# Four layers of attention around a scan on one core: ScalarE's table loads, filler matmuls and five rules of the order

## The chip, the cores and the metric

The kernel runs on one core of a Trainium2 chip. The metric is the device time of one execution in microseconds (us), the median of three runs.

## What is computed

Four layers run one after the other on a batch of 2, with T = 256 tokens of width 128, and a context of 512 tokens. Layer 0 is a decoder block (self attention with a distance bias, cross attention, a gated feed-forward net). Layer 1 is cross attention with 8 heads, then a scan over the 256 tokens. Layer 2 is self attention, cross attention and a feed-forward net, layer 3 is cross attention. Every attention here has 16 heads but that of layer 1. Cut to what matters:

```python
# layer 1, after its attention
xn = _layernorm(x, g2, beta2)
U = (xn @ W_in.T + b_in) @ Bmat
def step(s, u_t):
    s = jax.nn.silu(s @ A.T) + u_t
    return (s, s)
_, states = jax.lax.scan(step, zeros, U.transpose(1, 0, 2))
x = residual + einsum('tbs,sh->bth', states, Cmat) + mod
# every attention
scores = einsum('bhqd,bhkd->bhqk', q, k) * scale
out = einsum('bhqk,bhkd->bhqd', softmax(scores), v)
```

## The kernel before

**Units and groups.** Six attentions for two batches make twelve units, numbered 0 to 11 (attention `u // 2`, batch `u % 2`). Units 0 and 1 are the self attention of layer 0, 2 and 3 its cross attention, 4 and 5 the attention of layer 1 (8 heads, so two groups of 4 heads; all others have four groups), then comes the scan, then 6 and 7 (self attention of layer 2, with a triangle multiplied in by GpSimd), 8 and 9, and 10 and 11. Groups are numbered through the program: unit 4 has groups 16 and 17, unit 5 has 18 and 19.

**What one group does.** TensorE makes scores with the queries on the partitions (`scores`, L842, eight tiles of 128 x 512 for 512 keys) in one of three PSUM banks, the ring. VectorE takes each tile's row maximum (L1278) and frees the bank. After the last tile VectorE splits the maxima in two bf16 parts (L1286, L1288), TensorE transposes them (`shift`), and ScalarE copies them out. For the first group of most units ("direct", L855) the copy goes straight into two rows of `q_pack` (L1122, about 1 us); for the others it goes to `shift_t` and a DMA writes it into `q_pack`. Only then can TensorE make the scores again with the keys on the partitions and the maxima subtracted (`step`, L878, one for each 128 keys, into `st_ps`), ScalarE takes exp (L1111), and TensorE multiplies with the values (`values`, L915, into `o_ps`). After the group's last values ScalarE drains `o_ps` (`drain`, L1117), TensorE transposes (`finish`, L967), and VectorE divides. Steps are numbered through the program: 48 to 55 are those of unit 4, 56 to 63 those of unit 5.

**The chain of a unit.** After a unit's last `finish` comes its chain (`chain`, L151): output projection, residual, one to three norms (`stats`, `pow` on GpSimd at L1497, `norm`, `nT` at L825), a feed-forward net where there is one (`glu` L1028, `relu`, `ffout` L1045; `tokd` is a norm's scale and bias on VectorE), and at its end the query of unit u+2 (`qproj` L1007, `qsplit`, and `qload`, six DMAs issued by SyncE at L738). Unit u+2 can't make scores before they have landed. The keys of later units (`kproj` L1007, `krest` L1514 on GpSimd, `ksplit`, `kload` L777) and values (`vproj` L1018) lie between.

**The order.** `schedule` (L345) lays all these items in one list, `SCHED`, by a greedy planner: `needs` (L218) says what must have come before what, `parts` (L183) what each costs, and of the items that are free the one with the least cost is next. Every engine runs its part of every item in that one order, so an item moved in the list moves on every engine. A line in `needs` is a rule of the list, whether or not the data asks for it.

**Filler.** `dense` (L925) puts matmuls whose result nobody reads into `st_ps`. They are issued after each scores tile of the first group of the units in `BETWEEN` = (4, 5, 8, 10) (one each), after the shift of that group (three), and while units 8 and 10 wait for their queries (`WHILE_WRITTEN`). `keep_clock` does the same around the scan.

**Tables.** ScalarE's Exp and Tanh share one table set, Silu is in another; Copy, Identity and Relu are in both. The compiler puts a load (ACT_TABLE_LOAD) in front of the first activation that needs another set. The scan's 255 Silu activations are at L1224.

## Time and profile before

| | us |
|---|---|
| median of 3 runs | 621.46 |
| lowest, highest | 621.20, 622.25 |
| the profiled execution's own time | 627.03 |
| its span, first to last instruction | 625.2 |

In the span TensorE is busy for 549.7 us (88%), VectorE for 308.9 (49%), ScalarE for 266.4 (43%) and GpSimd for 123.8 (20%). Times in rows count from the start of the span. A row of the timeline gives start, length, engine, line, operation, output and inputs, and how often it follows on itself; in brackets stands how long the engine was idle before, and what it waited for. PE is TensorE, ACT ScalarE, DVE VectorE, POOL GpSimd, SPq the DMA queue of SyncE. The scan runs from 247.4 to 383 us.

### The profile page before, as it was taken

What the parts mean: (1) busy time and instruction counts of PE and PEld (TensorE: products, weight loads), DVE (VectorE), ACT (ScalarE), POOL (GpSimd) and SP (SyncE); (2) the same over time, 40 slices, a digit from 0 to 9 for tenths busy, and PEclk for the clock granted to TensorE, in tenths of its full rate; (3) what the DMA queues carried; (4) which work ended last, traced back from release to release, by engine and by line L of the source; (5) the groups of instructions that cost most, each with busy time, mean ns of one, the idle gap of its engine ahead of it and who ended that gap; (6) DMA issues with size and microseconds to landing.
All of it is one profiled execution on the core that took longest, in us unless ns stands there. A gap on an engine that the chain in (4) does not pass through costs nothing.

```text
span 625.2 us, 10448 instructions
## 1 busy us (share of the span) xinstructions
PE 549.7 (88%) x3946; PEld 287.8 (46%) x3946; DVE 308.9 (49%) x810; ACT 266.4 (43%) x578; POOL 123.8 (20%) x123
## 2 busy tenths in 40 slices
PE   4899888999988788999999999878888899799884
PEld 3665543346455243555555555544433334244332
DVE  4846488876267532000000000667577894577772
ACT  1246545564433353333333332255615557046553
POOL 9314500011020105910000000035711002010000
PEclk9999998999888988999999998679998999979997
DMA  5711310000220110000000000230140010200000
GB/s 152 290 52 41 79 53 25 2 2 2 77 51 0 43 35 0 2 1 0 1 2 1 0 1 0 78 79 3 18 86 22 15 19 1 43 1 21 7 11 10
DMA packets 41473, 20.78 MB, mean 33 GB/s; under 512 B 19462, under 2 KB 40511, under 8 KB 41280
## 3 DMA queue, kind: packets, MB, share of 16 engines
q1 hardware_dynamic: 38550, 15.42, 10.2%
q10 hardware_dynamic: 2872, 4.68, 2.1%
q8 instruction: 32, 0.52, 0.4%
q14 instruction: 19, 0.16, 0.1%
HBM read 6.54 MB, written 0.79 MB: 12 GB/s over the span
## 4 chain that ended last, share of the span: by engine, by line
PE 56%; DVE 22%; issue 6%; DMA 6%; ACT 5%; SPq 3%; POOL 1%; DVEq 0%; ACTq 0%; POOLq 0%
PE st_ps L923 13%; DVE rowmax L1278 13%; PE st_ps L942 8%; PE st_ps L878 6%; PE o_ps L915 5%; PE ring L842 5%; PE ring L1007 2%; PE ring L819 2%; SPq L738 2%; ACT probs_e L1111 2%; PE ring L1018 2%; DMA z_scratch<-attn 2%; DMA q_pack<-qp 2%; DVE shift_p L1286 1%; PE ring L967 1%
## 5 line engine op out<-in xcount | busy, mean ns | idle before, releaser
L1278 DVE TENSOR_REDUCE rowmax<-ring 128x1 f32<-128x512 f32 (+1 forms) x288 | 183.5, 683 | 37.0 <-PE ring L842 27.4
L1111 ACT ACTIVATE probs_e<-st_ps 128x1024 f32<-128x1024 f32 x144 | 144.7, 1024 | 93.9 <-PE st_ps L878 78.0
L923 PE MATMUL st_ps<-dist_sb,idb_sb 128*128 128x512 bf16 x268 | 104.4, 397 | 0.0
L1224 ACT ACTIVATE w_sb<-st_ps 64x2 f32<-64x2 f32 x255 | 42.1, 165 | 92.2 <-PE st_ps L942 92.1
L842 PE MATMUL ring<-k_odd,q_pack 96*128 96x256 bf16 (+1 forms) x224 | 64.0, 341 | 14.6 <-issue 4.8
L942 PEld LDWEIGHTS st_ps<-w_sb 64*64 64x64 f32 x508 | 47.7, 131 | 59.2 <-ACT w_sb L1224 59.2
L942 PE MATMUL st_ps<-w_sb 64*64 64x2 f32 x508 | 69.4, 204 | 0.4 <-ACT w_sb L1224 0.4
L1458 DVE TENSOR_TENSOR w_sb<-w_sb 64x512 f32<-64x512 f32 x1 | 0.7, 682 | 135.5 <-ACT w_sb L1224 135.5
L1497 POOL TENSOR_TENSOR rs<-ve,half 128x2 f32<-128x2 f32 x20 | 14.1, 704 | 263.7 <-DVE ve L1349 199.5
L878 PE MATMUL st_ps<-q_pack,k_odd 128*128 128x256 bf16 x320 | 54.8, 285 | 3.0 <-ACT probs_e L1111 2.2
L842 PE MATMUL ring<-k_even,q_pack 96*128 96x512 bf16 x128 | 46.4, 389 | 5.6 <-DVE rowmax L1278 3.6
L1514 POOL TENSOR_TENSOR kf<-kf,kp 128x512 f32<-128x512 f32 x8 | 9.3, 1158 | 176.4 <-ACT kf L1159 176.2
L842 PEld LDWEIGHTS ring<-k_odd,q_pack 96*128 96x128 bf16 x224 | 21.3, 103 | 46.0 <-DVE rowmax L1278 21.2
L915 PE MATMUL o_ps<-probs_e,v_even 128*16 128x256 f32 x512 | 41.6, 402 | 0.3
L878 PEld LDWEIGHTS st_ps<-q_pack,k_odd 128*128 128x128 bf16 x320 | 29.7, 101 | 24.9 <-issue 9.0
L1297 DVE RECIPROCAL rden<-ring 128x8 f32<-128x8 f32 x44 | 8.9, 203 | 61.9 <-PE ring L967 61.8
L878 PE MATMUL st_ps<-q_pack,k_even 128*128 128x256 bf16 x256 | 38.7, 277 | 0.5 <-ACT probs_e L1111 0.5
L878 PEld LDWEIGHTS st_ps<-q_pack,k_even 128*128 128x128 bf16 x256 | 22.1, 98 | 20.3 <-issue 11.0
L915 PE MATMUL o_ps<-probs_e,v_odd 128*16 128x256 f32 (+1 forms) x384 | 28.9, 385 | 0.6
L923 PEld LDWEIGHTS st_ps<-dist_sb,idb_sb 128*128 128x128 bf16 x268 | 26.0, 97 | 6.3 <-issue 2.0
L1122 ACT ACTIVATE q_pack<-ring 2x1024 bf16<-2x1024 bf16 x9 | 9.1, 1011 | 42.4 <-PE ring L855 42.4
L930 PE MATMUL st_ps<-dist_sb,idb_sb 128*128 128x512 bf16 x84 | 26.2, 402 | 0.0
(188 smaller groups left out, 662.3 us busy)
## 6 DMA issues: line engine op xcount, KB each, us to landing
q_pack<-qp SPq DMA_DIRECT2D x72, 64.0 KB, 2.0
k_even<-kp SPq DMA_DIRECT2D x24, 128.0 KB
k_odd<-kp SPq DMA_DIRECT2D x24, 128.0 KB, 2.4
w_sb<-in_w ACTq DMA_DIRECT2D x1, 2048.0 KB
k_odd<-kp SPq DMA_DIRECT2D x18, 64.0 KB
tok_sb<-in_toks ACTq DMA_DIRECT2D x1, 832.0 KB, 7.2
q_pack<-shift_t SPq DMA_DIRECT2D x35, 4.0 KB
ctxT_sb<-in_ctx_t SPq DMA_DIRECT2D x1, 512.0 KB, 6.3
```

What stands on the lines that cost most here:

```text
L738: sp.dma_start(q_term(u, n)[:, 0:HEADS[layer] * T].rearrange("p (h t) -> p h t", t=T), qp[b][:, Q_TERM[n], :]).then_inc(q_landed[u], 16)
L819: pe.matmul(dst[:, i * 128:(i + 1) * 128], ones_row[:, :], row_sb[:, ROW[name], :], start=(i == 0), stop=False, skip_group_check=True)
L842: last = nc.tensor.matmul(to, q_rows(u, 0, rows_n)[:, h * T + qt * 128:h * T + (qt + 1) * 128], k_rows(u, 0, rows_n)[:, h * n_keys:(h + 1) ...
L878: last = nc.tensor.matmul(to, k_rows(u, 0, rows_n)[:, h * n_keys + kt * 128:h * n_keys + (kt + 1) * 128], q_rows(u, 0, rows_n)[:, h * T:(h ...
L915: last = nc.tensor.matmul(o_ps[32 * j:32 * j + wide, 0:T], v[:, kt, heads_of(gi)[j], :], e[:, j * T:(j + 1) * T], start=(kt == 0), stop=(k ...
L923: nc.tensor.matmul(st_ps[1][:, 0:512], idb_sb[:, :], dist_sb[:, :, :].rearrange("p t k -> p (t k)"), start=True, stop=True)
L930: nc.tensor.matmul(st_ps[steps % 2][:, 0:512], idb_sb[:, :], dist_sb[:, :, :].rearrange("p t k -> p (t k)"), start=True, stop=True)
L942: nc.tensor.matmul(scan_ps[:, (t - 1) * B:t * B], W("at", S_STATE), G[:, t - 1, :], start=False, stop=(t == T - 1), skip_group_check=True) ...
L1111: nc.scalar.activation(probs_e[n % 3][:, :], st_ps[n % 2][:, :], ACT.Exp, scale=exp_scale(STEPS[n][0])).then_inc(exp_done, 1)
L1224: nc.scalar.activation(G[:, t, :], scan_ps[:, (t - 1) * B:t * B], ACT.Silu).then_inc(scan_g, 1)
L1278: nc.vector.tensor_reduce(rowmax[gi % 2][:, qt, j0:j0 + n], src[:, :].rearrange("p (h k) -> p h k", h=n), AX_X, ALU.max)\
L1497: nc.gpsimd.tensor_tensor(rs[b][:, :], ve[b][:, :], half[:, 0:QT], ALU.pow).then_inc(chain_s[b], 1)
```

## The change

One activation of a single element with Silu is put behind the drain of unit 5's last group, and one with Exp behind the scan; the compiler's loads move to them. The three filler matmuls after a shift are left out in all four places (those after each scores tile stay). And `needs` gets five rules. For u = 0, 2, 6 and 8, the second step of unit u+1 has to wait in the list for the drain of unit u's last group. And the `finish` of unit 9's third group has to wait for `tokd` of unit 8.

```diff
--- before.py
+++ after.py
@@ -313,6 +313,10 @@
     for f in range(4):
         line([("glu", 3, f)], ("ffout", 2))
     line([("relu", 9)], ("ffout", 8))
+
+    for u in (0, 2, 6, 8):
+        line([("step", STEP_AT[(GROUP_AT[(u + 1, 0)], 1)])], ("drain", last_group(u)))
+    line([("tokd", 8, "b"), ("finish", GROUP_AT[(9, 2)])])
     line([("win", 4)], ("ffout", 3))
     line([("win", 5)], ("uproj", 4))
 
@@ -432,7 +436,7 @@
         BANK[_i] = (_k, _uses[_k])
         _uses[_k] += 1
 
-STEPS_AHEAD = {item: sum(i[0] == "step" for i in SCHED[:n]) for n, item in enumerate(SCHED) if item[0] in ("scores", "dense", "shift")}
+STEPS_AHEAD = {item: sum(i[0] == "step" for i in SCHED[:n]) for n, item in enumerate(SCHED) if item[0] in ("scores", "dense")}
 IN_CHAIN = {"stats", "pow", "norm", "tokd", "zadd", "outmul"}
 CHAIN = {}
 _n = [0] * B
@@ -529,6 +533,7 @@
         rs = [sb(f"rs{b}", [128, QT]) for b in range(B)]
         half = sb("half", [128, 8])
         q_scale = sb("q_scale", [128, 1])
+        table = sb("table", [128, 2])
         half_b = sb("half_b", [128, 4])
         cstats = sb("cstats", [128, 8, 6])
         cmv = sb("cmv", [128, 8, 2])
@@ -953,8 +958,6 @@
                     dense(WHILE_WRITTEN[item[1:]], STEPS_AHEAD[item])
                 elif kind == "shift":
                     shift(item[1])
-                    if GROUPS[item[1]][1] == 0 and GROUPS[item[1]][0] in BETWEEN:
-                        dense(3, STEPS_AHEAD[item])
                 elif kind == "step":
                     step(item[1])
                 elif kind == "values":
@@ -1115,6 +1118,9 @@
                     if gi >= 2:
                         filled(act, ("finish", gi - 2))
                     nc.scalar.activation(o_sb[gi % 2][:, :], o_ps[:, 0:T], ACT.Copy).then_inc(o_taken, 1)
+                    if gi == GROUP_AT[(5, 1)]:
+
+                        nc.scalar.activation(table[:, 0:1], half_b[:, 0:1], ACT.Silu)
                 elif kind == "shift":
                     gi = item[1]
                     src = filled(act, item)
@@ -1222,6 +1228,8 @@
                         if t >= 2:
                             act.wait_ge(scan_h, t - 1)
                         nc.scalar.activation(G[:, t, :], scan_ps[:, (t - 1) * B:t * B], ACT.Silu).then_inc(scan_g, 1)
+
+                    nc.scalar.activation(table[:, 1:2], half_b[:, 0:1], ACT.Exp)
                 elif kind == "mod1":
                     src = filled(act, item)
                     nc.scalar.activation(pmean[:, :], src[0:P_PROG, 0:B], ACT.Copy).then_inc(free(item), 1)
```

The planner lays a new list. It differs in five stretches: from unit 0's end to unit 1's end; from unit 2's end to unit 5's first group, the largest; around unit 6's end; at unit 8's end; and in the last steps of unit 9. What stands in it at three places:

**TensorE, unit 4's first group.** L842 are scores tiles, L930 (L935 after) filler, L855 (L860) the direct shift, L878 (L883) steps, L1028 (L1031) `glu` of unit 3. Before:

```order
L825 MATMUL ring<-id_sb,nrm 128x128 x2
L842 MATMUL ring<-k_odd,q_pack 128x512
L855 MATMUL ring<-idb_sb,shift_p 2x128 x8
L930 MATMUL st_ps<-dist_sb,idb_sb 128x512 x3
L1028 MATMUL ring<-XT,w_sb 128x256 x4
L878 MATMUL st_ps<-q_pack,k_odd 128x256 x8
L842 MATMUL ring<-k_odd,q_pack 128x512
L1028 MATMUL ring<-XT,w_sb 128x256 x2
L878 MATMUL st_ps<-q_pack,k_odd 128x256 x4
L1028 MATMUL ring<-XT,w_sb 128x256 x2
L842 MATMUL ring<-k_odd,q_pack 128x512
L915 MATMUL o_ps<-probs_e,v_odd 32x256 x4
```

After:

```order
L847 MATMUL ring<-k_odd,q_pack 128x512 x2
L860 MATMUL ring<-idb_sb,shift_p 2x128 x8
L847 MATMUL ring<-k_odd,q_pack 128x512
L883 MATMUL st_ps<-q_pack,k_odd 128x256 x8
L847 MATMUL ring<-k_odd,q_pack 128x512 x3
L883 MATMUL st_ps<-q_pack,k_odd 128x256 x4
L830 MATMUL ring<-id_sb,nrm 128x128 x2
L847 MATMUL ring<-k_odd,q_pack 128x512
L920 MATMUL o_ps<-probs_e,v_odd 32x256 x4
L847 MATMUL ring<-k_odd,q_pack 128x512
L1031 MATMUL ring<-XT,w_sb 128x256 x4
L864 MATMUL ring<-idb_sb,shift_p 8x128 x2
```

The filler behind the shift is gone, the steps stand right behind one scores tile, and unit 3's `glu` has gone from between shift and steps to behind the tiles of group 17. Further up, `kproj` of unit 8 stood before the first tile and now stands in unit 4's last steps, and three tiles now stand ahead of unit 3's last `finish`.

**TensorE, from unit 4's last steps to the first tiles of unit 5.** L825 (L830) with nrm is `nT`, L1007 (L1010) from XT the query of unit 5. Before:

```order
L825 MATMUL ring<-id_sb,nrm 128x128 x2
L878 MATMUL st_ps<-q_pack,k_odd 128x256 x4
L1007 MATMUL ring<-XT,w_sb 128x256
L915 MATMUL o_ps<-probs_e,v_odd 32x256 x4
L878 MATMUL st_ps<-q_pack,k_odd 128x256 x4
L915 MATMUL o_ps<-probs_e,v_odd 32x256 x12
L967 MATMUL ring<-id_sb,o_sb 128x128 x2
L825 MATMUL ring<-id_sb,attn 128x128 x2
L1007 MATMUL ring<-ctxT_sb,w_sb 128x512
L819 MATMUL ring<-row_sb,ones_row 128x128 x2
L983 MATMUL ring<-w_sb,z 128x128 x2
L842 MATMUL ring<-k_odd,q_pack 128x512
```

After:

```order
L920 MATMUL o_ps<-probs_e,v_odd 32x256 x4
L883 MATMUL st_ps<-q_pack,k_odd 128x256 x4
L920 MATMUL o_ps<-probs_e,v_odd 32x256 x12
L830 MATMUL ring<-id_sb,nrm 128x128 x2
L970 MATMUL ring<-id_sb,o_sb 128x128 x2
L1010 MATMUL ring<-XT,w_sb 128x256
L830 MATMUL ring<-id_sb,attn 128x128 x2
L824 MATMUL ring<-row_sb,ones_row 128x128 x2
L986 MATMUL ring<-w_sb,z 128x128 x2
L1010 MATMUL ring<-ctxT_sb,w_sb 128x512
L830 MATMUL ring<-id_sb,nrm 128x128 x2
L847 MATMUL ring<-k_odd,q_pack 128x512
```

Unit 5's query was made ahead of unit 4's last values; now it stands behind them, and unit 4's own norm transposes stand ahead of unit 5's first tile.

**GpSimd, the last groups of unit 7.** L1514 (L1522) is `krest` of unit 11, L1497 (L1505) `pow` of unit 6, probs_m is the triangle. Before:

```order
L1551 TENSOR_SCALAR cn<-ctx_sb,crs 128x128 x4
L1530 TENSOR_TENSOR probs_m<-probs_e,tri_sb 128x512 x4
L1514 TENSOR_TENSOR kf<-kf,kp 128x512
L1497 TENSOR_TENSOR rs<-ve,half 128x2
L1530 TENSOR_TENSOR probs_m<-probs_e,tri_sb 128x512
```

After:

```order
L1559 TENSOR_SCALAR cn<-ctx_sb,crs 128x128 x4
L1538 TENSOR_TENSOR probs_m<-probs_e,tri_sb 128x512 x5
L1505 TENSOR_TENSOR rs<-ve,half 128x2
L1522 TENSOR_TENSOR kf<-kf,kp 128x512
L1538 TENSOR_TENSOR probs_m<-probs_e,tri_sb 128x512
```

`pow` went ahead of `krest`, and a triangle ahead of it.

## Rows read from the trace of the kernel before

**Rows 1.** The page: TensorE's busy time, and the chain that ended last, by engine.

```profile
PE 549.7 (88%) x3946; PEld 287.8 (46%) x3946; DVE 308.9 (49%) x810; ACT 266.4 (43%) x578; POOL 123.8 (20%) x123
...
PE 56%; DVE 22%; issue 6%; DMA 6%; ACT 5%; SPq 3%; POOL 1%; DVEq 0%; ACTq 0%; POOLq 0%
```

**Rows 2.** Busy time by stretch: start:end, us, PE, PEld, DVE, ACT, POOL, PEclk, DMA.

```profile
180.40:185.00 4.60, 4.55 (x19) 3.46 (x20) 1.12 (x3) 1.48 (x2) 0.00 (x0) 0.63 0.48 114
...
547.50:552.00 4.50, 4.46 (x19) 2.37 (x20) 3.19 (x7) 1.01 (x1) 1.45 (x2) 0.50 0.01 2
```

**Rows 3.** Timeline around the scan: the two table loads and their neighbours.

```profile
238.38 0.38 ACT L1130 ACTIVATE z<-ring 128x256 f32<-128x256 f32 x1 [1.72 <-PE ring L825]
...
247.44 1.28 ACT L1224 ACT_TABLE_LOAD   x1
...
247.52 1.04 PE L937 MATMUL st_ps<-w_sb 64*64 64x512 f32 x2 [0.21 <-issue]
...
248.74 0.17 ACT L1224 ACTIVATE w_sb<-st_ps 64x2 f32<-64x2 f32 x1
...
388.61 0.38 ACT L1139 ACTIVATE XT<-ring 128x256 f32<-128x256 f32 x1 [5.63 <-PE ring L825]
...
409.46 1.28 ACT L1111 ACT_TABLE_LOAD   x1
...
410.99 1.94 ACT L1111 ACTIVATE probs_e<-st_ps 128x1024 f32<-128x1024 f32 x2 [0.25 <-PE st_ps L878]
```

**Rows 4.** Timeline of the direct shift in unit 8, then in unit 10.

```profile
466.55 1.01 ACT L1122 ACTIVATE q_pack<-ring 2x1024 bf16<-2x1024 bf16 x1 [9.56 <-PE ring L855]
...
467.84 1.04 PE L878 MATMUL st_ps<-q_pack,k_even 128*128 128x256 bf16 x8
...
548.48 1.46 PE L930 MATMUL st_ps<-dist_sb,idb_sb 128*128 128x512 bf16 x3
...
548.59 1.01 ACT L1122 ACTIVATE q_pack<-ring 2x1024 bf16<-2x1024 bf16 x1 [15.31 <-PE ring L855]
...
551.01 1.91 PE L878 MATMUL st_ps<-q_pack,k_odd 128*128 128x256 bf16 x8
```

**Rows 5.** Timeline from unit 3's last values to unit 4's first steps.

```profile
167.16 1.81 PE L915 MATMUL o_ps<-probs_e,v_even 128*16 128x256 f32 x24
...
173.01 0.38 PE L842 MATMUL ring<-k_odd,q_pack 96*128 96x512 bf16 x1
...
180.45 0.61 PE L855 MATMUL ring<-idb_sb,shift_p 128*2 128x128 bf16 x8 [0.87 <-DVE shift_p L1288]
...
181.09 1.01 ACT L1122 ACTIVATE q_pack<-ring 2x1024 bf16<-2x1024 bf16 x1 [1.40 <-PE ring L855]
...
185.06 1.04 PE L878 MATMUL st_ps<-q_pack,k_odd 128*128 128x256 bf16 x8
```

**Rows 6.** Timeline from unit 4's last values to unit 5's second group.

```profile
205.65 1.82 PE L915 MATMUL o_ps<-probs_e,v_odd 128*32 128x256 f32 x24
...
211.57 0.38 PE L842 MATMUL ring<-k_odd,q_pack 96*128 96x512 bf16 x1
...
219.02 1.01 PE L855 MATMUL ring<-idb_sb,shift_p 128*2 128x128 bf16 x8 [0.87 <-DVE shift_p L1288]
...
222.63 1.29 DVE L1278 TENSOR_REDUCE rowmax<-ring 128x1 f32<-128x512 f32 x2 [3.16 <-PE ring L842]
...
231.00 1.05 PE L878 MATMUL st_ps<-q_pack,k_odd 128*128 128x256 bf16 x8 [0.37 <-DMA q_pack<-shift_t]
```

**Rows 7.** Timeline of unit 6's chain up to unit 8's first tile.

```profile
447.97 1.16 POOL L1514 TENSOR_TENSOR kf<-kf,kp 128x512 f32<-128x512 f32 x1
...
449.20 0.73 POOL L1497 TENSOR_TENSOR rs<-ve,half 128x2 f32<-128x2 f32 x1
...
451.67 0.44 PE L825 MATMUL ring<-id_sb,nrm 128*128 128x128 f32 x2 [1.96 <-DVE nrm L1359]
...
459.88 0.39 PE L842 MATMUL ring<-k_even,q_pack 96*128 96x512 bf16 x1 [0.18 <-DMA q_pack<-qp]
```

## Prediction

> **What bounds the kernel now.** I read the page first: TensorE is busy for 88% of the span, and the chain that ended last lies on it for 56%, on VectorE for 22% and on ScalarE for only 5% [rows 1]. So no engine is a plain bound; what counts is who waits for whom where one unit hands over to the next. I therefore read the timeline at the places that the order moves: around the scan [rows 3], behind the direct shifts [rows 4], from unit 3 to unit 5 [rows 5, 6] and from unit 6 to unit 8 [rows 7]. Of TensorE's clock I read the stretches [rows 2].
>
> The largest hole is between units 3 and 5. Unit 3's last values end at 168.97, unit 4's first tile comes at 173.01, its first step at 185.06 [rows 5]: 16 us in which ScalarE has almost no exp to do. The same shape comes again in unit 5: last values of unit 4 end at 207.47, first tile at 211.57, the next group's step only at 231.00 [rows 6].
>
> **Table loads.** The loads take 1.28 us each [rows 3], and a chain view would give both to ScalarE. But look at what runs beside them. The first goes from 247.44 to 248.72; the matmul that the first Silu waits for goes from 247.52 to 248.56. Without the load Silu would start at about 248.6, not 248.74: a gain of 0.14 us. The second ends at 410.74, and the exp behind it still waited 0.25 us for its step: no gain. Bounds: nothing, and 1.28 for the first. I take 0.1, by the matmul's end. The new loads are covered: ahead of the z copy at 238.38 ScalarE idles 1.72 us, and load (1.28) and one-element activation (0.17, as the Silu row) take 1.45; behind the scan it idles 5.63 us. If the first cover were gone, unit 5's chain would be up to 1.5 us late.
>
> The Trainium skill, page "ScalarE: Activation LUTs", section "What ACT_TABLE_LOAD costs", adds a drain of 1380 ns to the load and says to budget 2.66 us for each switch. The trace agrees with its 1283 ns; it shows no drain, since Silu starts 0.02 us behind the load [rows 3]. By the page both switches would be worth 5.3 us and the sum would come to 609.0.
>
> **Filler behind the shift, four places.** It costs only where it outlasts what the step waits for anyway, ScalarE's copy. In unit 8 the copy ends at 467.56 and the step starts at 467.84 [rows 4]; with the filler gone the tiles behind the shift still wait, the third one for the very bank that this copy frees, so I take nothing. In unit 10 the clock is at 1.2 GHz (granted 0.50) [rows 2], the filler takes 1.46 us, twice what it would at 2.4 GHz, the copy ends at 549.60 and the step starts at 551.01 [rows 4]. Of these 1.41 us one tile must still come behind the copy, about 0.48 (a quarter of the 1.91 for eight products of half its columns): 0.9 gained, between 0 and 1.4. Units 4 and 5 are in the next part.
>
> **Unit 3 to the scan.** Four steps, all from rows 5 and 6.
> (a) Unit 4's tiles. Three stand ahead of unit 3's last finish, so they could start as soon as the query of unit 4 has landed. From `nT` to first tile such a query takes 8.2 us (451.67 to 459.88, the wait ended by its DMA [rows 7]), and behind the query stand in the new list four steps (0.52 each, half of the 1.04 for two [rows 5]) and six values (0.60, a third of 1.81), 5.7 us, where one step and four values stood, 2.9. I take the first tile 2.2 us earlier, at 170.8. From it to the shift took 7.44 us; VectorE needs 0.645 us a tile (1.29 for two [rows 6]), 5.2 for eight, and unit 3's last division (about 0.6, a tile's worth) is now among them. So the shift comes at about 178.8, 1.6 us earlier.
> (b) Steps. They now start when the copy ends, which was 182.10, and not at 185.06: another 3.0, in all 4.6.
> (c) Unit 4's end. The 3.0 us of `glu` and one `kproj` (about 1.0, as the scan's first product, which has as many columns [rows 3]) move into the 22.4 us between first step and last values. At worst they simply add: 207.47 - 4.6 + 4.0 = 206.9. At best the steps of group 17, whose tiles are now done early, no longer wait, and it ends at 200. I take 202, as most of ScalarE's time there is idle now. Unit 5's query stands behind these values, so unit 5 starts 8.2 us later, at 210.2 against 211.57: 1.4 gained, between +3.4 and -3.5. SyncE's queue has `kload` of unit 8 ahead of that query; its six issues must be over when the query is split, or they delay it.
> (d) Unit 5. Its eight tiles took 7.45 us to the shift; eight times 0.645 and 0.5 at the ends is 5.7. The rest was unit 4's residual and norm on VectorE, which now stand ahead of the tiles: 1.8 gained. Behind the shift VectorE idled 3.16 us [rows 6], as group 19's tiles stood behind three fillers and a projection of unit 4; I take 1.8 of it, between 0 and 3.2. From 231.00 to the scan nothing changes.
> Sum: 1.4 + 1.8 + 1.8 = 5.0 us.
>
> **The five rules.** u = 0: unit 1's steps are held back for unit 0's drain, and unit 2's query is made somewhat earlier, but the steps held back then stand before its first tile on TensorE: 0, between one tile's reduction (0.65) lost and one gained. u = 2 is in (a). u = 6: GpSimd's `krest` (1.16 us) stood ahead of `pow`, which waited until 449.20 [rows 7]; it now follows, but a triangle comes ahead. With the earlier drain I take 1.0 for unit 8's start, whose first tile waited for the DMA; bounds 0 and 2. u = 8 and the `tokd` rule: norms of unit 8 end earlier, but its last `nT` stands in both lists behind unit 9's last finish: 0.3, from 0 to 0.5.
>
> **Sum.** 0.1 + 0.9 + 5.0 + 1.0 + 0.3 = 7.3 us of the profiled execution's 627.03 (span 625.2): 619.7. That execution is 5.6 us above the median 621.46; I take the gain off the median: 614.2.
>
> **Rivals.** The bound for a difference that a measurement can tell is 0.2%, 1.24 us.
> - *Unit 5's query becomes the bound.* (c) at its worst end: unit 5 starts 3.5 late, (d) gives back 3.6, so the stretch is worth 0.1, and 621.46 - 0.1 - 2.3 = 619.1. For it: the query stands behind everything of unit 4, and three norms and six DMAs must run before. Against: ScalarE's idle time.
> - *Both loads lie on the path* (the row for the PE's end is a modelled one, and the second Exp could be held by the load): 2.57 in place of 0.1, 611.8. This is also the direction of the page's rule on table switches. Against: the 0.25 us wait.
> - *The clock.* Slower. The granted clock is already 0.63 and 0.50 behind two of the shifts, with the filler there [rows 2]. A group's four steps and values and the next tiles are 6.6 us of TensorE at 2.4 GHz (4 x 0.52, 4 x 0.60 and 8 x 0.26), 13.2 at 1.2. If without filler half clock holds through a whole first group, each place loses 6.6 less the 2.2 that it loses now (half of 4.5). One place leaves 2.9 of the gain; two, 8.8, decide it and give 623.0; three give 627.4. Against: in both of these stretches it fell with filler present, so filler didn't prevent it.
> - *All absorbed.* The list moves work, TensorE's 88% remains, 621.4.
> - *All of (c) and (d)* at the good end: 609.5.
>
> The Trainium skill, page "TensorE: Matmul & The Clock Gate", section "HAM oscillation — how this bites in real kernels", speaks against leaving filler out: where TensorE waits, it is throttled and the next work starts cold. The trace agrees only in part: with three fillers at the place, the grant was 0.50 [rows 2].
>
> **Chances.** Forecast 0.52, query 0.20, loads 0.05, clock 0.08, absorbed 0.07, good end 0.08. Faster by over 0.2%: 0.52 + 0.20 + 0.05 + 0.08 = 0.85; within: 0.07; slower: 0.08. The low end 609.0 is the sum with (c) and (d) at their good ends (8.4), 2 for unit 6, 1.4, 0.5 and 0.1. The high end 621.0 takes in the query rival with the small terms at nothing. Outside lie the clock, half of the absorbed case and the rest.
>
> **What would show it.** Silu starts at once behind the first matmul, without a load, and no load near unit 6's first exp. Unit 4's first step 4 to 5 us nearer to unit 3's last values (now 16.1 us); last values of unit 4 to first tile of unit 5 grown from 4.1 to about 8 us, ended by a DMA; shift of unit 5 to its second group's step under 10 us (now 12.0); step behind unit 10's copy by half a us. Krest behind `pow` in unit 6's chain. I am wrong if the scan starts less than 3 us earlier, or if the granted clock behind the shifts stays low for much longer than 4.5 us.

## The result, and the profile after

| | us |
|---|---|
| the change, median of its four executions (mean of the three that the ratio uses: 630.47) | 631.75 |
| beside it, the kernel before | 621.33 |
| ratio | 1.0146, 95% interval 1.0079 to 1.0213 |
| again, in a later comparison (e4) | ratio 1.0117, 1.0061 to 1.0172 |
| profiled execution of the change | 629.34, span 627.5 |

The change makes the kernel slower, by about 1.3% or 8 us; I had forecast 7.3 faster. In some executions of every kernel here (24 of 131 of the kernel before beside the runs, 37 of 77 with the rule for u = 2; no run shows why) the granted clock stays at 0.50 all through the scan, which costs some 75 to 85 us; the ratios leave them out, and also the executions more than 1.5% above the fastest of their kernel (with these in, e4 would be at 1.009), and where the traced execution was of the first kind I read only stretches outside the scan.

The page of the changed kernel, beside [rows 1]:

```profile
PE 539.5 (86%) x3913; PEld 285.0 (45%) x3934; DVE 311.5 (50%) x810; ACT 267.6 (43%) x580; POOL 123.6 (20%) x123
```

TensorE is busy for 10 us less (33 matmul records fewer, of which the filler left out makes 12; the others are missing from the trace), and yet the span is longer. The shares of the chain that ended last hardly move (TensorE 60% where it had 56%). What has moved shows only by place.

**Around the scan** (timeline, [rows 3]):

```profile
236.44 1.28 ACT L1123 ACT_TABLE_LOAD   x1
...
237.74 0.20 ACT L1123 ACTIVATE table<-half_b 128x1 f32<-128x1 f32 x1
...
248.24 1.04 PE L942 MATMUL st_ps<-w_sb 64*64 64x512 f32 x2 [0.20 <-ACT w_sb L1224]
...
249.32 0.17 ACT L1230 ACTIVATE w_sb<-st_ps 64x2 f32<-64x2 f32 x1 [1.18 <-PE st_ps L942]
...
410.57 1.92 PE L883 MATMUL st_ps<-q_pack,k_odd 128*128 128x256 bf16 x8
...
411.67 1.94 ACT L1114 ACTIVATE probs_e<-st_ps 128x1024 f32<-128x1024 f32 x2 [1.55 <-PE st_ps L883]
```

The tables went as forecast. Silu now waits for its matmul alone: 249.32 - 248.24 = 1.08 behind the matmul's start, where it was 248.74 - 247.52 = 1.22, so 0.14 us gained. The first exp of unit 6 starts 1.10 behind its step, as before (410.99 - 409.90 = 1.09): nothing. But the scan, which was to start 5 us earlier, starts 0.7 later (248.24 against 247.52).

**Unit 3 to unit 4** (timeline, [rows 5]):

```profile
168.78 0.82 PE L847 MATMUL ring<-k_odd,q_pack 96*128 96x512 bf16 x2
...
176.57 0.61 PE L860 MATMUL ring<-idb_sb,shift_p 128*2 128x128 bf16 x8 [0.87 <-DVE shift_p L1296]
...
178.28 1.89 PE L883 MATMUL st_ps<-q_pack,k_odd 128*128 128x256 bf16 x8
...
201.16 0.38 ACT L1120 ACTIVATE o_sb<-o_ps 128x256 f32<-128x256 f32 x1 [0.76 <-PE o_ps L920]
```

By these times everything comes earlier than I took: first tile 4.2 earlier (I took 2.2), shift 3.9 (1.6), steps 6.8 (4.6), and unit 4's last values end at 201.1, 6.4 earlier, where I took 202. But most of that is not the order. In before the granted clock was 0.50 from 154.1 to 160.9 us, from 181.4 to 184.8 and from 198.5 to 201.9. Two later runs, explained below, have full clock here: e6 with the old list and e18 with the rule's. From group 11's drain to unit 4's last drain, first before and the change, then e6 and e18 (busy time by stretch; start:end, us, PE, PEld, DVE, ACT, POOL, PEclk, DMA):

```profile
126.44:207.53 81.09, 73.02 (x529) 43.30 (x526) 47.62 (x137) 38.67 (x60) 12.04 (x16) 0.92 0.10 27
125.31:201.16 75.85, 69.19 (x521) 38.68 (x521) 47.19 (x132) 38.37 (x58) 11.64 (x16) 0.96 0.07 17
127.76:203.23 75.47, 67.08 (x528) 38.55 (x526) 47.50 (x137) 38.86 (x61) 12.04 (x16) 1.00 0.12 29
125.60:198.79 73.19, 66.61 (x522) 37.67 (x521) 46.78 (x133) 38.30 (x58) 11.11 (x15) 1.00 0.07 18
```

Counted from group 11's drain, unit 4's first tile, shift, first step and last drain come at 43.5, 50.9, 53.9 and 75.5 us in e6, and at 42.2, 50.0, 51.7 and 73.2 in e18. At one and the same clock the new order is worth 1.3, 1.0, 2.2 and 2.3 us at these places; I had 2.2, 1.6, 4.6 and 5.5.

**Unit 4 to unit 5** (timeline, [rows 6]). All of it is lost again here:

```profile
200.56 1.53 DVE L1367 TENSOR_SCALAR nrm<-X,mv,rs 128x128 f32<-128x128 f32 x2 [0.88 <-POOL rs L1505]
200.60 1.16 POOL L1528 TENSOR_TENSOR kp<-kf,kp 128x512 bf16<-128x512 f32 x1
...
201.78 3.94 SPq L782 DMA_DIRECT2D k_even<-kp  x6
...
205.76 2.50 SPq L743 DMA_DIRECT2D q_pack<-qp  x4
...
212.85 0.61 PE L847 MATMUL ring<-k_odd,q_pack 96*128 96x512 bf16 x1 [2.22 <-DMA q_pack<-qp]
...
220.79 0.61 PE L860 MATMUL ring<-idb_sb,shift_p 128*2 128x128 bf16 x8 [0.88 <-DVE shift_p L1296]
...
230.78 1.05 PE L883 MATMUL st_ps<-q_pack,k_odd 128*128 128x256 bf16 x8 [0.39 <-DMA q_pack<-shift_t]
```

From unit 4's last drain to unit 5's first tile it takes 11.69 us, where I took 8.2 from unit 8's chain. Four rows say why. `nrm` takes 1.53 us in place of 0.6, and GpSimd's `ksplit` of unit 8 runs from 200.60 to 201.76. The six issues of that unit's `kload` occupy SyncE's queue until 205.72, so the query, whose first part was ready at 204.56, is issued only at 205.76. And from the last of its issues that the chain follows to the landing it takes 3.85 us, while `kload`'s transfers are still on the DMA engines (busy for 0.45 of the wait, the last column but one of the row 201.16:212.85 below), as the chain of waits shows:

```profile
200.59 1.17 issue
201.76 0.34 DVE nrm L1367
...
208.31 0.60 SPq L743
208.95 3.85 DMA q_pack<-qp
```

By the DMA view's median from issue to landing the six parts of unit 5's query took 3.4 us in the change and 2.0 in before, where no key transfer stood close to them:

```profile
q_pack<-qp SPq DMA_DIRECT2D x6, 64.0 KB, 2.0
```

And the clock: the change, from group 11's drain by way of unit 3's last drain, unit 4's last drain and unit 5's first tile to the scan:

```profile
125.31:168.92 43.61, 39.70 (x323) 22.22 (x323) 24.37 (x70) 23.29 (x37) 6.18 (x9) 0.96 0.11 29
168.92:201.16 32.24, 29.50 (x199) 16.46 (x198) 22.81 (x62) 15.07 (x22) 5.46 (x7) 0.95 0.01 1
201.16:212.85 11.69, 4.40 (x20) 2.56 (x21) 6.25 (x18) 3.79 (x7) 3.59 (x4) 0.84 0.45 103
212.85:249.32 36.47, 28.78 (x168) 13.24 (x170) 15.34 (x35) 14.04 (x20) 8.10 (x6) 0.87 0.09 22
```

A granted clock of 0.84 over 11.69 us means 3.7 us at 1.2 GHz (0.16 of 11.69, twice, since half clock counts a half). In the change the clock falls while TensorE has nothing to do before unit 5, and unit 5's first tiles, at 0.61 and 0.63 us in place of 0.38, run at the lower level. In before it fell three times between 153 and 203 us, in the stretch that I read most closely; from group 11's drain to the scan both had 0.92.

**Unit 6 to unit 8** (timeline, [rows 7]):

```profile
450.27 0.72 POOL L1505 TENSOR_TENSOR rs<-ve,half 128x2 f32<-128x2 f32 x1
...
451.03 2.63 DVE L1367 TENSOR_SCALAR nrm<-r,mv,rs 128x128 f32<-128x128 f32 x2 [0.76 <-POOL rs L1505]
451.07 1.15 POOL L1522 TENSOR_TENSOR kf<-kf,kp 128x512 f32<-128x512 f32 x1
...
453.71 0.44 PE L830 MATMUL ring<-id_sb,nrm 128*128 128x128 f32 x2 [2.69 <-DVE nrm L1367]
...
463.56 0.38 PE L847 MATMUL ring<-k_even,q_pack 96*128 96x512 bf16 x1
```

`krest` is behind `pow`, as the order said, and thereby beside `nrm`, which takes 2.63 us (`krest` from 451.07 and a triangle from 452.30 on). Measured from group 20's drain, unit 8's first tile is 2.1 later (463.56 - 422.29 = 41.27 against 459.88 - 420.68 = 39.20), where I took 1.0 earlier. The norm is the smaller part of that: `pow` came 0.5 earlier, so its transpose is only 0.4 later (31.42 against 30.99 behind the drain). The other 1.6 lie between transpose and tile, 9.85 us in place of 8.21: 24 values matmuls of unit 7 now stand ahead of the query's projection, and the granted clock was 0.83 there and 1.00 in before:

```profile
453.71:463.56 9.85, 8.98 (x86) 4.86 (x89) 2.83 (x11) 1.42 (x4) 3.88 (x4) 0.83 0.21 55
```

By group 31's drain, unit 8's last, 0.2 us of the 2.1 are left (86.7 us behind group 20's drain against 86.5).

**The filler** (timeline, [rows 4], unit 10):

```profile
552.23 1.01 ACT L1128 ACTIVATE q_pack<-ring 2x1024 bf16<-2x1024 bf16 x1 [15.61 <-PE ring L860]
...
553.69 1.91 PE L883 MATMUL st_ps<-q_pack,k_odd 128*128 128x256 bf16 x8
```

In unit 8 the step starts 0.28 behind the copy (471.51 against 471.23), as before; in unit 10 it starts 0.45 behind it and not 1.41. 0.96 gained, 0.9 forecast.

### The profile page after: what moved, and what is told of

Same layout as the page of the kernel before. It is cut to its first block, busy times and chain, and to the rows that moved or that the text cites. A ratio compares the mean times of both kernels' runs of the same rounds, so it can differ in the third digit from the quotient of the medians.

```text
span 627.5 us, 10405 instructions
## 1 busy us (share of the span) xinstructions
PE 539.5 (86%) x3913; PEld 285.0 (45%) x3934; DVE 311.5 (50%) x810; ACT 267.6 (43%) x580; POOL 123.6 (20%) x123
## 4 chain that ended last, share of the span: by engine, by line
PE 60%; DVE 19%; ACT 6%; issue 6%; DMA 5%; SPq 3%; POOL 1%; DVEq 0%; ACTq 0%; POOLq 0%
PE st_ps L928 12%; DVE rowmax L1286 11%; PE st_ps L947 9%; PE st_ps L883 8%; PE ring L847 6%; PE o_ps L920 6%; DMA q_pack<-qp 3%; PE ring L1010 2%; SPq L743 2%; PE ring L824 2%; ACT probs_e L1114 2%; PE ring L1021 2%; PE ring L970 1%; PE o_ps L909 1%; ACT o_sb L1120 1%
## 5 line engine op out<-in xcount | busy, mean ns | idle before, releaser
L1286 DVE TENSOR_REDUCE rowmax<-ring 128x1 f32<-128x512 f32 (+1 forms) x288 | 183.3, 684 | 43.5 <-PE ring L847 33.3
L928 PE MATMUL st_ps<-dist_sb,idb_sb 128*128 128x512 bf16 x252 | 97.4, 393 | 0.1
L847 PE MATMUL ring<-k_odd,q_pack 96*128 96x256 bf16 (+1 forms) x224 | 65.9, 349 | 17.9 <-issue 5.7
L1505 POOL TENSOR_TENSOR rs<-ve,half 128x2 f32<-128x2 f32 x20 | 14.1, 704 | 288.3 <-DVE ve L1357 226.5
L883 PE MATMUL st_ps<-q_pack,k_odd 128*128 128x256 bf16 x320 | 57.0, 295 | 2.5 <-ACT probs_e L1114 1.8
L883 PEld LDWEIGHTS st_ps<-q_pack,k_odd 128*128 128x128 bf16 x320 | 30.4, 104 | 25.4 <-issue 9.7
L920 PE MATMUL o_ps<-probs_e,v_even 128*16 128x256 f32 x512 | 39.7, 388 | 0.5 <-ACT o_sb L1120 0.4
L1522 POOL TENSOR_TENSOR kf<-kf,kp 128x512 f32<-128x512 f32 x8 | 9.4, 1179 | 155.2 <-ACT kf L1165 154.9
L883 PE MATMUL st_ps<-q_pack,k_even 128*128 128x256 bf16 x256 | 38.1, 275 | 0.5 <-ACT probs_e L1114 0.5
L883 PEld LDWEIGHTS st_ps<-q_pack,k_even 128*128 128x128 bf16 x256 | 22.3, 98 | 18.2 <-issue 10.0
L928 PEld LDWEIGHTS st_ps<-dist_sb,idb_sb 128*128 128x128 bf16 x268 | 25.9, 97 | 5.8 <-issue 0.9
L1120 ACT ACTIVATE o_sb<-o_ps 128x256 f32<-128x256 f32 x44 | 16.8, 381 | 23.6 <-PE o_ps L920 13.9
```

Source lines behind the costliest of these rows:

```text
L847: last = nc.tensor.matmul(to, q_rows(u, 0, rows_n)[:, h * T + qt * 128:h * T + (qt + 1) * 128], k_rows(u, 0, rows_n)[:, h * n_keys:(h + 1) ...
L883: last = nc.tensor.matmul(to, k_rows(u, 0, rows_n)[:, h * n_keys + kt * 128:h * n_keys + (kt + 1) * 128], q_rows(u, 0, rows_n)[:, h * T:(h ...
L920: last = nc.tensor.matmul(o_ps[32 * j:32 * j + wide, 0:T], v[:, kt, heads_of(gi)[j], :], e[:, j * T:(j + 1) * T], start=(kt == 0), stop=(k ...
L928: nc.tensor.matmul(st_ps[1][:, 0:512], idb_sb[:, :], dist_sb[:, :, :].rearrange("p t k -> p (t k)"), start=True, stop=True)
L1120: nc.scalar.activation(o_sb[gi % 2][:, :], o_ps[:, 0:T], ACT.Copy).then_inc(o_taken, 1)
L1286: nc.vector.tensor_reduce(rowmax[gi % 2][:, qt, j0:j0 + n], src[:, :].rearrange("p (h k) -> p h k", h=n), AX_X, ALU.max)\
```

## The experiments

Each was timed in five rounds beside the kernel before on its chip; n is the number of executions compared; where there is only one, it stands beside the mean of before. "Length" is from group 11's drain to the scan's first Silu in that run's trace, and "clk" the granted clock in it: in the kernel before this was 122.30 us at 0.92, in the change 124.01 at 0.92.

| run | edit | n | ratio to before (95%) | length, clk |
|---|---|---|---|---|
| e1_tables | tables alone | 9 | 0.9965 (0.993 to 0.9999) | 120.8, 0.93 |
| e2_filler | filler out alone | 9 | 0.9977 (0.9927 to 1.0027) | 115.5, 0.97 |
| e3_rules | five rules alone | 1 | 628.79 us against 623.1, no interval | 122.2, 0.94 |
| e4_change_again | the change | 4 | 1.0117 (1.0061 to 1.0172) | 124.1, 0.92 |
| e5_rule2 | rule u = 2 alone | 1 | 627.76 us against 622.8, no interval | 120.8, 0.94 |
| e6_rule6 | rule u = 6 alone | 10 | 1.003 (0.9997 to 1.0064) | 116.2, 0.99 |
| e7_no_rules | change less the rules | 8 | 0.9996 (0.9958 to 1.0034) | 120.4, 0.93 |
| e8_rest | u = 0, 8, `tokd` alone | 8 | 1.0012 (0.9971 to 1.0052) | 119.2, 0.93 |
| e9_move | change, unit 8's keys behind the query | 8 | 1.0058 (1.0023 to 1.0093) | 119.6, 0.94 |
| e10_fill | change, filler in the wait | 9 | 1.0042 (1.0003 to 1.008) | 122.7, 0.94 |
| e11_both | both of these | 6 | 1.0038 (0.9996 to 1.008) | 121.0, 0.96 |
| e12_without_2 | change less rule u = 2 | 6 | 0.9991 (0.9947 to 1.0034) | 120.5, 0.92 |
| e13_before | before, as if it were a change | 9 | 1.0015 (0.9977 to 1.0053) | 123.7, 0.90 |
| e14_held_before | before, GpSimd waits for two norms | 6 | 0.9904 (0.9867 to 0.9941) | 113.7, 1.00 |
| e15_held_change | change, GpSimd waits for four norms | 0 | none to compare | 121.7, 0.93 |
| e16_tables_held | e14 and the tables | 5 | 0.9898 (0.9858 to 0.9938) | 113.6, 1.00 |
| e17_held_no_filler | e16, no filler in unit 10 | 6 | 0.9906 (0.9855 to 0.9957) | 116.5, 0.96 |
| e18_rule2_mended | see below | 8 | 0.9929 (0.988 to 0.9978) | 114.0, 0.99 |

### The parts alone

The first three are cuts of the change's own diff: the two one-element activations; the three lines on the filler; the lines in `needs`.

> Edit: only the two one-element activations; filler and order stay as before. Theory A (the new order costs the time): the tables are worth what the two profiles show, Silu no longer 0.14 us behind the first matmul's end and nothing at the second load: 621.2, between 620.9 and 621.5, no difference that can be measured. Theory B (the filler's absence costs the time through the clock): the same here. Theory C (the early load delays unit 5's chain, since it stands ahead of the copy to z): slower by up to 1.5 us, 622 to 623, and the z copy would start more than 0.2 us behind its transpose.

> Edit: only the filler behind the four direct shifts is left out; tables and order stay as before. Theory A (order): faster by 0.5 to 1.5 us (the step behind unit 10's copy 0.65 us earlier, as in the changed kernel, and something behind units 4 and 5, where three fillers took 0.8 to 1.5 us): 620.0 to 621.0. Theory B (clock): the granted clock falls more often behind the shifts, the time is spread wider and is at least 5 us above before, 626 or more, which is most of the change's loss.

> Edit: only the five rules; filler and tables stay as before. Theory A (order): nearly all of the loss is here, 627 to 633. In its profile unit 5's first tile comes at 212 to 213.5 (211.57 before), ended by the DMA of its query, with the clock at about half while TensorE waits for it; the two norms ahead of that query take 1.5 us in place of 0.6, since krest runs on GpSimd at the same time. Theory B (clock through the missing filler): within 2 us of before, 620 to 623.

> The change itself, beside the parts on one chip, to have the sum and its spread again. Both theories: 628 to 634, and one execution in four or so with a long stretch at a lower clock. If the parts add up, its difference to before is the sum of the three others' within 1.5 us; if not, two parts make each other worse, and the likely pair is order and filler.

Tables and filler do no harm, alone (e1, e2) or together (e7, 0.2 us below before, where I had expected 0.8 to 4): the loss needs the order. Theory B, that the missing filler lets the clock fall, is out: e2 is not above before. Of e3 one execution could be compared, so the proof that it is the order has to come from the runs that take rules out (e7, e12). In e3's trace unit 5's first tile came at 213.0, 11.7 us behind unit 4's drain, as theory A had it. Whether the missing filler adds to the loss once the order is in isn't shown: e3 and e5, which keep the filler, have one execution each.

### The rules alone

```diff
+    for u in (2,):        # e5; (6,) in e6; (0, 8) and the tokd line in e8
+        line([("step", STEP_AT[(GROUP_AT[(u + 1, 0)], 1)])], ("drain", last_group(u)))
```

> Edit: only the rule for u = 2 (unit 3's second step behind unit 2's last drain), which alone re-lays the list from unit 2's end to unit 5. Theory A (this rule carries the loss: unit 5's query is made only behind unit 4's last values, so TensorE waits for its DMA, the two norms ahead of it stand under krest on GpSimd, and the clock falls to half in that wait, which costs TensorE 5 us at half speed): 3 to 6 us above before. In its profile the clock is at 0.50 from about 209 to 215. Theory B (the losses are at unit 6 and unit 9): within 1 us of before.

> Edit: only the rule for u = 6. Theory A: krest moved right behind pow now runs beside the norm that was waiting for it, nrm takes 2.6 us in place of 1.65, and unit 8's query is issued 1 to 3 us later: 0 to 2 us above before. Theory B (the prediction's step on u = 6): 1.0 faster.

> Edit: tables and filler as in the change, but none of the five rules. Theory A (all of the loss is the order's): 0.8 to 4 us below before, as the sum of the two parts alone was (-2.2 and -1.4 by the ratios of the first comparison, both within their uncertainty). Theory B (filler and order make each other worse, and the filler alone costs through the clock with the tables moved): at or above before.

> Edit: only the rules for u = 0 and u = 8 and the one on tokd. Theory A (u = 2 and u = 6 carry the loss): within 1 us of before. Theory B (unit 9's end, where the changed kernel's drains 32 to 35 came 1.5 us further behind than drain 31): 1 to 2 us above.

Rule u = 6 costs 1.9 us by the ratio, with an interval from -0.2 to 4.0: a loss isn't clear of noise, but the gain of 1.0 that I took lies outside. The three others together make no difference that can be measured, though in e8's trace unit 9 does get longer (from group 31's drain to group 35's 25.9 us in place of 24.2, as in the change). Of e5 again one execution counts. e12, below, closes it: the change without the rule for u = 2 is at 0.9991, the change at 1.0117, so that rule carries most of the loss (7.8 us between the two, within 4.4).

### What it is in the rule for u = 2

```diff
 SCHED = schedule()
+for _m in (("ksplit", 8), ("kload", 8)):
+    SCHED.remove(_m)
+_at = SCHED.index(("qload", 5)) + 1
+SCHED[_at:_at] = [("ksplit", 8), ("kload", 8)]                        # e9, e11
+SCHED.insert(SCHED.index(("nT", 4, "a")), ("dense", 5, 0))            # e10, e11: 14 fillers
+SCHED.insert(SCHED.index(("scores", GROUP_AT[(5, 0)], 0)), ("dense", 5, 1))   # and 8
```

> Edit: the change, but ksplit and kload of unit 8 stand right behind the qload of unit 5 in place of ahead of it. Theory A (unit 5's query is late because unit 8's keys stand in its way: the norm ahead of it is held by ksplit on GpSimd, 1.53 us in place of 0.6, and its DMAs take 3.9 us behind the last issue in place of 2, as they share the DMA engines with kload): from unit 4's last drain to unit 5's first tile 8.5 us in place of the 11.7 of the changed kernel's trace, and 2 to 4 us less in the time than the change. Theory B (the wait is the chain's own length, nine handovers in a row): 11 us or more in that place, within 1 us of the change.

> Edit: the change, with 14 filler matmuls ahead of nT of unit 4 and 8 ahead of unit 5's first tile, where TensorE idles (3.6 and 2.2 us in the changed kernel's trace). Theory A (the clock's fall behind that idle time costs about half of the 6 us at half speed): the granted clock stays at 1 from unit 4's last drain to unit 5's first tiles, first tile where it was, and 1.5 to 3 us less in the time than the change. Theory B (the half clock lies beside VectorE's row maxima and costs nothing): within 1 us of the change.

> Edit: the two edits together. If both of theory A hold and add up: 4 to 6 us less than the change, which is about before's time. If the change's loss is the length of the chain alone: within 1 us of the change, as fillers then only lie in a wait.

> Edit: the change without its rule for u = 2 (tables, filler and the other four rules stay). Theory A (that rule carries the loss): 4 to 6 us less than the change, within 1.5 us of before (the rule for u = 6 still costs up to 1). Theory B (the parts make each other worse): no more than 2 us less than the change.

e9's timeline shows queue and DMAs free: the query is issued at 204.32, and unit 5's tile comes 9.3 us behind unit 4's drain, not 11.7 (I had expected 8.5). But `nrm` is still held:

```profile
200.28 1.54 DVE L1371 TENSOR_SCALAR nrm<-X,mv,rs 128x128 f32<-128x128 f32 x2 [0.88 <-POOL rs L1509]
200.33 1.16 POOL L1532 TENSOR_TENSOR kp<-kf,kp 128x512 bf16<-128x512 f32 x1
...
208.08 1.53 DVE L1371 TENSOR_SCALAR nrm<-X,mv,rs 128x128 f32<-128x128 f32 x2 [0.88 <-POOL rs L1509]
...
210.15 0.63 PE L851 MATMUL ring<-k_odd,q_pack 96*128 96x512 bf16 x1
```

I had meant to clear the norm too, and did not: on GpSimd nothing stood between `pow` and `ksplit` in the new list either, so the move left its order there as it was. And with the query landing earlier it is the second norm, unit 4's own at 208.08 with `krest` beside it, that the first tile waits for: its transpose stands ahead of the tile on TensorE (209.67). In e10 the fillers hold the clock at 1.00 through the wait, which stays as long (202.56 to 214.23):

```profile
202.56:214.23 11.67, 8.85 (x42) 4.59 (x43) 6.25 (x18) 3.79 (x7) 3.60 (x4) 1.00 0.45 102
214.23:249.40 35.17, 27.80 (x169) 11.75 (x170) 15.16 (x35) 14.07 (x21) 8.19 (x6) 0.90 0.09 23
```

By the ratios e9 gives 3.7 and e10 4.7 us back of the change's 7.3 on e4's chip, each within about 4, so e9's gain alone isn't clear of noise; the two together (e11) give 4.9. The traces are sharper. From unit 4's last drain to the first step of unit 5's second group it takes 29.6 us in the change, 27.1 in e9, 26.9 in e10 and 26.0 in e11, and 23.5 in before. They do not add up in e11 because eight fillers now stand between the transpose and the tile and are themselves waited for (1.7 us). In e10 the eight tiles to the shift take 6.52 us where the change took 7.94: 1.4 us of that are half clock. The Trainium skill, page "TensorE: Matmul & The Clock Gate", section "HAM oscillation — how this bites in real kernels", says that a TensorE left waiting is throttled and starts its next work cold. For this wait the traces agree: granted clock 0.84 without filler, 1.00 with it. For the places behind the shifts, where the change took filler out, no run shows a loss.

### A second trace of before, and GpSimd made to wait

```diff
                     nc.gpsimd.tensor_tensor(rs[b][:, :], ve[b][:, :], half[:, 0:QT], ALU.pow).then_inc(chain_s[b], 1)
                     chained(pool, item)
+                    if (u, tag) in [(5, 'a'), (6, 'a')]:      # e15 also (3, 'c'), (4, 'a')
+                        chained(pool, ("norm", u, tag))
```

> The kernel before itself, timed as if it were a change. Theory A (its first profiled execution, 627.03, had 20 us of half clock between group 11's drain and the scan, where its plain list needs 3 to 7, so my terms read clock as order): its trace this time shows group 11's drain to the scan's first Silu in 116 to 121 us, not 122.3, and less half clock there. Theory B (the 16 us from unit 3's last values to unit 4's first steps are the list's own): again 16 us, and 122 us for the whole. The ratio shows what a comparison with five rounds takes for a difference where there is none: 1.000 within 0.004.

> Edit: before, but GpSimd waits for the norm behind its pow in unit 5's and unit 6's chain, ahead of its clears for the scan and of the next triangle. Theory A (VectorE's norm is held while GpSimd works: 1.97 and 1.65 us in place of 0.6): both norms take 0.6 us, the scan starts 1.4 us earlier, and the time is 1.5 to 2.5 below before. Theory B (those norms wait for something else, as the rows of the first profile do not say what): nrm stays at 1.6 to 2.0 us, no change in the time.

> Edit: the change, with GpSimd waiting for the norm at four places (unit 3's third norm, unit 4's, unit 5's, unit 6's). Theory A: the norms ahead of unit 5's query and first tile take 0.6 in place of 1.53, that ahead of the scan 0.6 in place of 1.97, that of unit 6 0.6 in place of 2.63: 3 to 5 us less than the change, so 625 to 627. Theory B: within 1 us of the change.

> Edit: before with the tables of the change and GpSimd's two waits; neither the filler nor the rules. Theory A: the tables' 0.1 to 2 us and the held norms' 1.5 to 2.5 add up: 2 to 4 us below before, the fastest of all. Theory B: as the tables alone, or no difference.

The second trace of before (e13) is as slow in its stretch as the first (123.7 us), against my expectation of 116 to 121. But the same list up to the scan was traced in e2 and e6 too, where the clock fell less. One row each, over the same stretch, of e13, e6 and e16:

```profile
127.48:251.21 123.73, 106.10 (x715) 57.35 (x715) 64.68 (x183) 55.98 (x85) 23.37 (x25) 0.90 0.10 27
```

```profile
127.76:243.91 116.15, 97.28 (x715) 52.43 (x715) 64.70 (x183) 55.79 (x86) 23.36 (x25) 0.99 0.11 28
```

```profile
125.45:239.02 113.57, 96.00 (x715) 51.62 (x715) 63.33 (x183) 56.05 (x87) 20.19 (x23) 1.00 0.11 29
```

e13 and e6 have one list here, 715 matmuls, and the other engines' busy times agree; the 7.6 us between them go with the granted clock. The four traces with the rule for u = 2 and nothing mended (the change, e3, e4, e5) lie between 120.8 and 124.1, with a granted clock of 0.92 to 0.94; eight with the old list and no wait on GpSimd between 115.5 and 123.7, at 0.90 to 0.99. Not mended, the rule's list has no trace with a good clock in that whole stretch; the old one has two.

e14 shows the held norms. Ahead of the scan (timeline) the norm takes 0.60 us, and GpSimd's clear starts behind it:

```profile
236.67 0.60 DVE L1359 TENSOR_SCALAR nrm<-X,mv,rs 128x128 f32<-128x128 f32 x2 [0.88 <-POOL rs L1497]
237.38 1.80 POOL L1568 MEMSET q_pack<- 32x2048 f32 x1 [0.75 <-DVE nrm L1359]
...
442.52 0.60 DVE L1359 TENSOR_SCALAR nrm<-r,mv,rs 128x128 f32<-128x128 f32 x2 [1.62 <-POOL rs L1497]
```

In before the two took 1.97 and 1.65 us, and the chain of waits had said so in rows that I had not read: 1.28 of "issue" between two halves of a norm, while GpSimd's triangle ran from 450.01 to 451.28:

```profile
449.96 0.03 DVE nrm L1359
450.00 1.28 issue
451.28 0.34 DVE nrm L1359
```

e14 is 6 us faster than before (4 to 8), e16 6.3, where I had expected 1.5 to 2.5 and 2 to 4: far more than the 2.4 us of the two norms. Part of it can be placed. From unit 5's last drain to the scan's first Silu, e6 (no wait on GpSimd) and e14:

```profile
230.40:243.91 13.51, 9.29 (x33) 4.32 (x34) 3.88 (x12) 3.48 (x7) 8.33 (x6) 0.87 0.00 0
231.05:242.07 11.02, 8.03 (x33) 3.58 (x34) 2.52 (x12) 3.48 (x6) 5.27 (x4) 1.00 0.00 0
```

All fifteen traces without the wait take 12.4 to 13.6 us there, and in each the granted clock falls once; the five with it (e14 to e18) take 10.9 to 11.2, and it falls in e18 alone. So this wait is worth 1.2 to 2.7 us, the norm's 1.4 and in most traces the fall of the clock besides. Unit 6's wait gives less than its norm: the transpose comes 1.0 us earlier, but unit 8's first tile 1.5 later (40.7 us behind group 20's drain in e14, 39.2 in before), as the triangle put behind the norm is now waited for; at group 31's drain e14 is 1.3 ahead (85.2 against 86.5). That makes 2.5 to 4 of the 6 us. In both traces the granted clock is 1.00 from group 11 all the way to the scan; ahead of the first edit that can't be laid to the edit, and e17 and e18 have falls again. How much of the rest is the clock's chance stays open.

e15 had nothing to compare. In its trace unit 5's first tile comes 11.8 us behind unit 4's drain, no earlier than in the change, and the rows show why: `ksplit` now waits for the norm, `kload` is issued later, and the query stands behind it in the queue for longer.

```profile
201.35 0.60 DVE L1367 TENSOR_SCALAR nrm<-X,mv,rs 128x128 f32<-128x128 f32 x2 [0.88 <-POOL rs L1505]
...
203.27 3.94 SPq L782 DMA_DIRECT2D k_even<-kp  x6
...
207.25 1.22 SPq L743 DMA_DIRECT2D q_pack<-qp  x2
```

### Everything mended

e17 is e16 with the filler behind the shift kept for units 4, 5 and 8 alone. e18 has tables, no filler behind the shifts, the rules u = 0 and u = 2, the edits of e9 and e10, and GpSimd's wait at four norms.

> Edit: before with the tables, GpSimd's two waits, and without the filler behind unit 10's shift (the three other places keep theirs). Theory A (what the prediction gave that place, 0.9, is real, since its step started 1.41 us behind the copy before and 0.76 in the changed kernel): 0.5 to 1 us below the same kernel with that filler, so 5.5 to 7.5 below before. Theory B (the filler's absence costs more through the clock than it gives): at or above the kernel with the filler, 5 below before or less.

> Edit: tables, no filler behind the shifts, the rules for u = 0 and u = 2 alone, with unit 8's keys behind unit 5's query, fillers in the wait for it, and GpSimd's waits at all four norms. Theory A (the rule's three costs are the held norms, the shared queue and DMAs, and the clock, and without them its earlier steps are worth having): group 11's drain to the scan in 113 to 115 us, as with the old order and held norms, and 6 to 8 us below before. Theory B (the order itself is longer, since unit 5's query is made behind unit 4's last values and nothing else is left to do there): 116 us or more in that stretch, and 2 to 4 us above the kernel with the old order and the same waits.

The filler's 0.96 us, which the trace shows at its place (e2's and e17's expectations have 0.65 for it), doesn't show in the time (e17 against e16): smaller than what these rounds can tell. e18 is 0.9929, 4.4 us below before, where I had expected 6 to 8, and the change is 1.0117. The 11 to 12 us between them aren't the mending of the rule alone: the waits at units 5 and 6 alone gave before 6 us, and the other rules are out. Its stretch takes 113.95 us, as long as the old order with held norms, and unit 5's first tile comes 9.0 us behind unit 4's drain:

```profile
198.79:207.80 9.01, 8.71 (x42) 4.66 (x43) 4.39 (x16) 3.43 (x7) 3.07 (x4) 1.00 0.23 59
```

So the rule's order is not long in itself, and as it stands not better either: e16 and e18 can't be told apart. But in e18 the chain of waits ahead of unit 5's first tile runs over 2.8 us of filler; the order with less of it was not tried. The fastest kernels found are e14 and e16, which can't be told apart: medians of 616.7 and 616.9 us in the executions compared, where before had 622.5 on their chip.

## Why the prediction was wrong

- **Tables**, 0.1: right by the trace (0.14, and nothing for the second); e1's time leaves anything from 0.1 to 4.4 us. By the Trainium skill's page "ScalarE: Activation LUTs", section "What ACT_TABLE_LOAD costs" (5.3 us for two switches), e1 would have been at 0.9915, outside its interval; no drain shows in the changed trace either, where the one-element Silu starts 0.02 behind the load.
- **Filler**, 0.9 at unit 10 and nothing at unit 8: right by the trace (0.96 and 0).
- **(a), (b), and (c) up to unit 4's last values**: right in direction, too large. The change's last values end 6.4 us earlier, I had 5.5, but that is luck: before's own half clock is in it. At full clock in both (e18 against e6) the order gives 2.3. The 3.0 of step (b) were read where the clock was granted at 0.63 [rows 2]: from shift to step the traced before has 4.6 us, e6 2.9 and the change 1.7.
- **(c), "so unit 5 starts 8.2 us later"**: this step failed. I carried over the length of unit 8's chain from its transpose on, where the norm is already over and the keys are stored only behind the query (`kload` from 458.36, the query from 454.11). It took 11.69, 10.7 of it from the transpose on. I had even written that `kload`'s six issues "must be over when the query is split, or they delay it", and did not price it. What the trace shows in its place: norm held 0.9, queue 1.2, landing 3.85 in place of about 2. With the keys moved the first tile came 2.4 us earlier (e9), with the norms released alone not at all (e15). Still, unit 5 started only 1.3 us late, inside my worst end of 3.5.
- **(d), 3.6 given back**: the second failed step. From first tile to shift it took 7.94 us where I said 5.7: 1.4 of that are the half clock, by e10, and 0.8 are there at full clock too, with four matmuls of unit 4's input to the scan between the tiles. Only 1.5 us came back by the second group's step (230.78 against 231.00). My clock rival looked behind the shifts, where filler was taken out; the fall came ahead of the tiles, in a wait that the order had newly made.
- **u = 6, 1.0**: wrong in sign at unit 8's first tile (2.1 later), 0.2 later at unit 8's end, and by e6's time no gain. I saw `krest` go behind `pow`, and did not ask what runs on VectorE then; nor did I price unit 7's values ahead of the query's projection.
- **u = 8, 0.3**: wrong in sign in the trace (unit 9 takes 25.9 us in place of 24.2), nothing in the time.
- **The sum, "I take the gain off the median"**: this made the error large. By the two profiled executions the change costs 2.3 us (629.34 against 627.03); by the ratios 7 to 9. The profiled execution of before was 5.6 us above its median, and as much lay in the stretch that I meant to shorten, as half clock (0.92 there; 0.99 in e6, which took 6.2 us less for the same list). A gain read from such a stretch may not be taken off a median that does not have it.
- **Two slips in the rivals**, without weight: all of (c) and (d) at the good end gives 610.8 (8.4 and 2.3 off the median), not 609.5, and both loads on the path 611.7.

## What to carry to other kernels

When an order moves a GpSimd operation next to a VectorE one, look at VectorE's rows: the time in which one holds the other is worth more than the place in the list, and two waits on GpSimd for norms on the chain gave 6 us here, nearly as much as the whole change was to give. When a chain's length is carried over from another unit, list what else is in its queues at that time. And before a stretch is read for its waits, compare its granted clock with a second execution: a stretch at half clock looks longer than its order makes it.

## What was not expected of the hardware

- A norm of two VectorE instructions (SBUF to SBUF, 128x128 f32, 0.6 us) took 1.53 to 2.63 us where a GpSimd operation ran beside it, and 0.60 in e14, e15, e16 and e18 at the same places once GpSimd waited. In the change's chain the second half of the norm starts at 201.76, when `ksplit` ends (200.60 + 1.16). The Trainium skill, page "SBUF — State Buffer", section "SBUF: two separate sides", says that GpSimd and some kinds of VectorE instruction share a pair of ports under an exclusive lock, held for the whole instruction. The traces agree for the norm: it ends only behind the GpSimd operation beside it, whether that takes 1.16 us (1.53) or 1.80 (1.97), and VectorE's row maxima (reductions that read PSUM) were not slowed (in before four of them took 2.48 us from 403.30 on, with `krest` beside them from 404.11).
- One list of matmuls took 116.2 to 123.7 us in one and the same stretch, with a granted clock of 0.99 and 0.90 (e6, e13).
- With GpSimd's clears beside the norm ahead of the scan, the granted clock fell between unit 5's last drain and the scan in fifteen traces of fifteen; with GpSimd made to wait, in one of five.
